# Two buffers of destination factors, a split copy of the sums, and row statistics on ScalarE in a graph-attention kernel

### Which function is being tuned?

```python
Wh = (h @ W).reshape(n, H, D)                                  # n=8192, H=4, D=64
e_i = jnp.einsum('nhd,hd->nh', Wh, a_i)
e_j = jnp.einsum('nhd,hd->nh', Wh, a_j)
e = jax.nn.leaky_relu(e_i[:, None, :] + e_j[None, :, :], 0.2)
e = jnp.where(mask, -jnp.inf, e + adj_bias[:, :, None])        # mask = (adj == 0)
alpha = jax.nn.softmax(e, axis=1)
out = jnp.einsum('ijh,jhd->ihd', alpha, Wh).reshape(n, H * D)
x = _layernorm(x + jax.nn.elu(out), axis=-1)                   # layer 0
x = _layernorm(x + _L1_gnn_ref(x, adj, L1_gnn_H_v), axis=-1)   # layer 1
```

### What was edited?

The destination factors get two buffers instead of one, and the next supertile's are loaded at step 37 of the current one, all four heads after the gates of the supertile before. To pick the buffer by a constant, the loops of SyncE, GpSimd and ScalarE now hold two supertiles per turn (`halves`); those of VectorE and TensorE still hold one. The copy of the sums comes two steps earlier and in two parts: the numerators at step 2, after the last numerator product (`nums_done`), the denominators at step 3. For each row tile VectorE keeps only the reciprocal; the division is four ScalarE instructions with a per-row scale, mean and variance are three ScalarE instructions, and GpSimd's chain to the root is one instruction shorter. The size of the dynamic DMA scratch is set to 1024.

```diff
-        ab = sb("ab", [P, H, SUP])
+        ab = sb("ab", [P, 2, H, SUP])
...
-        ab_loaded = [sem(f"ab_loaded{h}") for h in range(H)]
-        ab_used, ab_freed, sums_copied, pool_passed = sem("ab_used"), sem("ab_freed"), sem("sums_copied"), sem("pool_passed")
+        ab_loaded = [sem(f"ab_loaded{b}") for b in range(2)]
+        sums_copied, pool_passed = sem("sums_copied"), sem("pool_passed")
+        nums_done = sem("nums_done")
...
-        eps_made, sp_passed = sem("eps_made"), sem("sp_passed")
+        r_made, sp_passed = sem("r_made"), sem("sp_passed")
...
+        SUMS_AT = (T % WR if T % WR else WR) - 2
...
+        def halves(eng, body):
+            for b in range(2):
+                body(b, b, b == 0, False)
+            with eng.Fori(1, NS // 2 - 1) as u:
+                for b in range(2):
+                    body(u * 2 + b, b, False, False)
+            for b in range(2):
+                body(NS - 2 + b, b, False, b == 1)
...
-            def load_ab(s):
+            def load_ab(s, b):
+                gate(sp, at_act, (s - 1) * T, sp_passed)
+                gate(sp, at_pool, (s - 1) * T, sp_passed)
...
-                    if h == H - 1:
-                        gate(sp, at_pool, s * T, sp_passed)
-                    elif h >= HA:
-                        gate(sp, ab_freed, s, sp_passed)
-                    elif h == HA - 1:
-                        gate(sp, at_act, s * T, sp_passed)
-                    else:
-                        gate(sp, ab_used, (s - 1) * (HA - 1) + h + 1, sp_passed)
-                    sp.dma_start(ab[:, h, :], sh.a_dram[h:h + 1, bass.ds(s * SUP, SUP)].to_broadcast([P, SUP])
-                                 ).then_inc(ab_loaded[h], 16)
+                    sp.dma_start(ab[:, b, h, :], sh.a_dram[h:h + 1, bass.ds(s * SUP, SUP)].to_broadcast([P, SUP])
+                                 ).then_inc(ab_loaded[b], 16)
...
+                    if c == 2 * TOP_AT + 7 and not last:
+                        load_ab(s + 1, 1 - b)
...
-                if not last:
-                    load_ab(s + 1)
...
-            def normalise(s, it):
+            def reciprocals(s, it):
...
-                dve.reciprocal(r4[:, it % 2, :], back[:, D:D + P:P // H])
-                dve.drain()
-                dve.tensor_tensor(out=agg[:, it % 2, :].rearrange("p (h d) -> p h d", h=H),
-                                  in0=back[:, 0:D].rearrange("p (h d) -> p h d", h=H),
-                                  in1=r4[:, it % 2, :].unsqueeze(2).to_broadcast([P, H, DH]), op=ALU.mult).then_inc(agg_made, 1)
-            def stats(s, it):
-                e = s * IT + it
-                need(dve, x1_made, e + 1)
-                need(dve, y_made, e + 1)
-                dve.bn_stats(st[:, :], y[:, it % 2, :])
-                dve.drain()
-                dve.bn_aggr(mv[:, it % 2, 0:2], st[:, :]).then_inc(mv_made, 1)
+                need(dve, agg_made, e)
+                dve.reciprocal(r4[:, it % 2, :], back[:, D:D + P:P // H]).then_inc(r_made, 1)
...
-                        for start, step in ((7, normalise), (19, stats)):
-                            if when(c, start) is not None:
-                                step(s - 1, when(c, start))
-            dve.sem_inc(agg_made, 1)
+                        if when(c, 7) is not None:
+                            reciprocals(s - 1, when(c, 7))
...
-            for it in range(IT + 1):
-                if it < IT:
-                    normalise(NS - 1, it)
-                if it >= 1:
-                    stats(NS - 1, it - 1)
+            for it in range(IT):
+                reciprocals(NS - 1, it)
...
         @block.gpsimd
         def _(pool):
-            def outer(s, c):
+            def outer(s, b, c):
+                if c == 0:
+                    gate(pool, ab_loaded[b], (s - b) * (8 * H) + 16 * H, pool_passed)
...
-                    if c == 0:
-                        gate(pool, ab_loaded[h], s * 16 + 16, pool_passed)
-                    last = pool.tensor_scalar(W[:, c % WR, h, :], ab[:, h, :], F.t[:, c, h:h + 1], 0.0, ALU.mult, ALU.add)
-                    if c == T - 1 and h < H - 1:
-                        last.then_inc(ab_freed, 1)
+                    last = pool.tensor_scalar(W[:, c % WR, h, :], ab[:, b, h, :], F.t[:, c, h:h + 1], 0.0, ALU.mult, ALU.add)
...
             def rstd(s, it):
...
-                need(pool, mv_made, s * IT + it + 1)
-                pool.tensor_tensor(out=mv[:, b, 1:2], in0=mv[:, b, 1:2], in1=eps[:, :], op=ALU.add)
+                gate(pool, mv_made, s * IT + it + 1, pool_passed)
+                pool.tensor_scalar(mv[:, b, 1:2], mv[:, b, 1:2], 1.0 / D, EPS, ALU.mult, ALU.add)
...
-                pool.tensor_tensor(out=mv[:, b, 3:4], in0=mv[:, b, 0:1], in1=mv[:, b, 2:3], op=ALU.mult)
-                pool.drain()
-                pool.tensor_scalar(mv[:, b, 3:4], mv[:, b, 3:4], -1.0, 0.0, ALU.mult, ALU.add).then_inc(rstd_made, 1)
+                pool.tensor_tensor(out=mv[:, b, 3:4], in0=mv[:, b, 0:1], in1=mv[:, b, 2:3], op=ALU.mult).then_inc(rstd_made, 1)
...
         @block.scalar
         def _(act):
-            def outer(s, c):
+            def outer(s, b, c):
+                if c == 0:
+                    need(act, ab_loaded[b], (s - b) * (8 * H) + 16 * H)
...
-                    if c == 0:
-                        need(act, ab_loaded[h], s * 16 + 16)
-                    last = act.activation(W[:, c % WR, h, :], ab[:, h, :], ACT.Copy, scale=F.t[:, c, h:h + 1])
-                    if c == T - 1 and h < HA - 1:
-                        last.then_inc(ab_used, 1)
+                    last = act.activation(W[:, c % WR, h, :], ab[:, b, h, :], ACT.Copy, scale=F.t[:, c, h:h + 1])
...
-            def copy_sums(s):
-                need(act, mm_done, s * T + T)
+            def copy_numerators(s):
+                need(act, nums_done, s + 1)
...
+            def copy_denominators(s):
+                need(act, mm_done, s * T + T)
...
+            def normalise(s, it):
+                e, b = s * IT + it, it % 2
+                need(act, low_made, e + 1)
+                need(act, r_made, e + 1)
+                for h in range(H):
+                    last = act.activation(agg[:, b, h * DH:(h + 1) * DH], back[:, h * DH:(h + 1) * DH], ACT.Copy, scale=r4[:, b, h:h + 1])
+                last.then_inc(agg_made, 1)
+            def stats(s, it):
+                e, b = s * IT + it, it % 2
+                need(act, y_made, e + 1)
+                act.activation(ex[:, b, :], y[:, b, :], ACT.Copy, accum_out=total[:, b:b + 1])
+                act.drain()
+                act.activation(mv[:, b, 0:1], total[:, b:b + 1], ACT.Copy, scale=-1.0 / D)
+                act.drain()
+                act.activation(ex[:, b, :], y[:, b, :], ACT.Square, bias=mv[:, b, 0:1], accum_out=mv[:, b, 1:2]).then_inc(mv_made, 1)
...
-                    if c == T % WR and not first:
-                        copy_sums(s - 1)
+                    if c == SUMS_AT and not first:
+                        copy_numerators(s - 1)
+                    if c == SUMS_AT + 1 and not first:
+                        copy_denominators(s - 1)
...
-                        for start, step in ((15, elu_exp), (26, norm), (30, score)):
+                        for start, step in ((9, normalise), (15, elu_exp), (20, stats), (26, norm), (30, score)):
...
+            act.sem_inc(agg_made, 1)
...
-            copy_sums(NS - 1)
+            copy_numerators(NS - 1)
+            copy_denominators(NS - 1)
...
+                    normalise(NS - 1, it)
...
+                    stats(NS - 1, it - 1)
...
-                        pe.matmul(acc[h // 2][half, :], V[:, c, h, :], W[:, c % WR, h, :], start=(c == 0), stop=(c == T - 1))
+                        last = pe.matmul(acc[h // 2][half, :], V[:, c, h, :], W[:, c % WR, h, :], start=(c == 0), stop=(c == T - 1))
+                if c == T - 1:
+                    last.then_inc(nums_done, 1)
...
-    nc = _bacc.Bacc("TRN2", target_bir_lowering=False, num_devices=1)
+    nc = _bacc.Bacc("TRN2", target_bir_lowering=False, num_devices=1, dynamic_dma_scratch_size=1024)
```

More of the change, by code:

```diff
@@ L661, in fast_layer0 @@
         y = sb("y", [P, 2, D])
-        st, s1, eps = sb("st", [P, 6]), sb("s1", [P, 2]), sb("eps", [P, 1])
+        total, s1 = sb("total", [P, 2]), sb("s1", [P, 2])
         gT = [ctx.enter_context(nc.psum_tensor(f"l0_gT{i}", [P, 2, SUP], F32)) for i in range(2)]
@@ L729, in store_x1, with body @@
                 sp.dma_start(sh.x1_dram[bass.ds(s * SUP + it * P, P), :], y[:, it % 2, :]).then_inc(x1_stored[it % 2], 16)
-            def body(s, first, last):
+            def body(s, b, first, last):
                 for c in range(T):
@@ L744, in body @@
                             load_window(sp, R, adj, 0, w, R.loaded1)
-                if not last:
-                    load_ab(s + 1)
             for i in range(2):
                 sp.sem_inc(x1_stored[i], 16)
-            load_ab(0)
+            load_ab(0, 0)
```

(14 more changed lines are left out.)

### Where does the old version spend its time?

The page is one execution under the profiler, slowest core; times in us unless marked ns, Lnnn a source line. Parts: engine busy times, 40 slices in busy tenths (PEclk is TensorE's granted clock), DMA queues, the critical chain, the costliest instruction groups (busy, mean ns, idle before and its releaser), DMA issues. The chain is left out here.

```text
span 5124.4 us, 81652 instructions
## 1 busy us (share of the span) xinstructions
PE 4775.6 (93%) x25172; PEld 2385.4 (47%) x25172; DVE 4334.2 (85%) x3327; ACT 3912.3 (76%) x6270; POOL 2905.7 (57%) x3536
## 2 busy tenths in 40 slices
PE   6699999999999999999999999499999999999998
PEld 4122222222222222222222222288888888888887
DVE  5899999999999999999999999467777777777775
ACT  3678878878888888888878888367777777777775
POOL 0879889889889889889889889200000000000001
PEclk9899999999999999999999999799999999999999
DMA  8655555555554554554554554498888888888883
GB/s 208 127 100 96 105 99 96 106 99 95 107 98 92 108 100 90 108 102 89 107 104 89 106 105 85 82 200 163 162 165 161 161 158 162 163 160 166 162 161 62
DMA packets 616580, 628.82 MB, mean 123 GB/s; under 512 B 27648, under 2 KB 603776, under 8 KB 616064
## 3 DMA queue, kind: packets, MB, share of 16 engines
q1 hardware_dynamic: 616064, 622.60, 64.3%
HBM read 605.55 MB, written 16.92 MB: 121 GB/s over the span
## 5 line engine op out<-in xcount | busy, mean ns | idle before, releaser
L780 DVE SCALAR_TENSOR_TENSOR l_W<-l_W,l_gT 128x2048 f32<-128x2048 f32 x1024 | 2289.5, 2269 | 6.0 <-POOL l_W L848 3.4
L1018 PE MATMUL l_acc<-l_W,V 128*64 128x512 f32 x8192 | 1957.1, 611 | 199.1 <-ACT l_oT L956 118.9
L1311 PE MATMUL l_acc<-l_x,l_w 128*128 128x257 f32 x8192 | 1782.6, 381 | 44.6 <-DMA l_x<-x_dram 35.0
L1311 PEld LDWEIGHTS l_acc<-l_x,l_w 128*128 128x128 f32 x8192 | 1557.6, 190 | 269.7 <-issue 36.9
L929 ACT ACTIVATE l_W<-l_ab,fac_t 128x512 f32<-128x512 f32 x2048 | 1315.5, 710 | 403.4 <-PE l_den L1023 304.1
L848 POOL TENSOR_SCALAR l_W<-l_ab,fac_t 128x512 f32<-128x512 f32 x2048 | 1394.4, 698 | 236.4 <-PE l_den L1023 218.3
L1018 PEld LDWEIGHTS l_acc<-l_W,V 128*64 128x64 f32 x8192 | 529.1, 138 | 1567.4 <-issue 852.3
L1274 ACT ACTIVATE l_w<-l_at,neg_bound,hv 128x512 f32<-128x512 f32 x1024 | 777.7, 806 | 465.7 <-PE l_acc L1311 453.2
L856 POOL TENSOR_TENSOR adj_ring<-adj_ring,l_shown 128x1024 f32<-128x1024 f32 x512 | 1099.8, 2148 | 39.0 <-ACT adj_ring L943 38.5
L1212 DVE SCALAR_TENSOR_TENSOR l_w<-l_at,l_w 128x1024 f32<-128x1024 f32 x512 | 624.6, 1220 | 480.4 <-ACT l_w L1274 479.2
L1023 PE MATMUL l_den<-l_W,fac_z 128*32 128x512 f32 x8192 | 984.6, 598 | 0.0
(11 more groups left out here) (114 smaller groups left out, 1114.2 us busy)
## 6 DMA issues: line engine op xcount, KB each, us to landing
adj_ring<-in_adj_dram SPq DMA_DIRECT2D x1024, 512.0 KB, 9.0
f_first<-in_adj_dram SPq DMA_DIRECT2D x32, 512.0 KB, 7.3
l_ab<-a_dram SPq DMA_DIRECT2D x64, 256.0 KB, 4.9
f_x_in<-in_x_dram SPq DMA_DIRECT2D x64, 128.0 KB, 5.1
E<-in_x_dram SPq DMA_DIRECT2D x64, 128.0 KB, 10.6
x_dram<-l_y SPq DMA_DIRECT2D x64, 128.0 KB, 1.8
l_x<-x_dram SPq DMA_DIRECT2D x16, 512.0 KB, 16.1
l_xn<-x_dram SPq DMA_DIRECT2D x16, 512.0 KB, 11.5
```

The source lines that it names most:

```text
L780: dve.scalar_tensor_tensor(out=w, in0=w, scalar=1.0, in1=g.unsqueeze(1).to_broadcast([P, H, SUP]), op0=ALU.max, op1=ALU.mult).then_inc(w_m ...
L1018: pe.matmul(acc[h // 2][half, :], V[:, c, h, :], W[:, c % WR, h, :], start=(c == 0), stop=(c == T - 1))
L1311: mm = pe.matmul(acc[b][it][:, 0:D + 1], w[:, g % RING, h * SUP + it * P:h * SUP + (it + 1) * P], X1[:, c, :], start=(c == 0), stop=(c == ...
```

### How fast was the old version?

| what | value |
|---|---|
| time, median of 3 | 5119.93 us |
| the profiled execution: time, its span | 5126.08 us, 5124.4 us |
| busy over the span: TensorE, VectorE, ScalarE, GpSimd | 93%, 85%, 76%, 57% |
| VectorE product `W` (L780) | 1024 x 2269 ns |
| VectorE transpose `gT` (L770) | 512 x 1259 ns |
| ScalarE reading of an accumulated sum (L943) | 512 x 187 ns |
| ScalarE factor product (L929) | 2048 x 710 ns |
| GpSimd factor product (L848) | 2048 x 698 ns |
| GpSimd product with the sign (L856) | 512 x 2148 ns |
| TensorE numerators (L1018), idle before them | 1957.1 us busy, 199.1 us idle |
| of that idle time, until the copy of the sums (L956) | 118.9 us |

### What was expected?

VectorE was taken to bound layer 0. About 50 us left of 66 us of removed work, plus 5 us for the boundary, less 1 us for the tail, gave 5066 us, between 5035 and 5104.

### What happened to the run time?

Change in run time: -1.6%.

| | before | after |
|---|---|---|
| time, median | 5120.24 us (4 runs, 5119.78 to 5130.98) | 5040.72 us (4 runs, 5039.26 to 5042.88) |
| ratio | | 0.9841, 95% interval 0.9829 to 0.9853 |
| span of the profiled execution | 5124.4 us | 5039.1 us |

What follows compares the result with a forecast made beforehand.

Steps and rivals of the forecast that it cites:

- VectorE bounds layer 0, and TensorE mostly waits for it.: Layer 0: VectorE busy 31.41 and 31.44 us in 32 us stretches sets the pace; TensorE, full too, mostly waits for its products.
- Its pause at the boundary is put down to issue; its loop stays as it is, so the pause stays.: Supertile boundary: VectorE idles 4.24 us, put down to issue, not factors or copies; this was to stay.
- 60 x 1.1 = 66 us of work leave VectorE, a quarter is given back, 50 us remain.: Row tiles: division and two statistics instructions leave VectorE, 66 us; a quarter lost to ScalarE and GpSimd, about 50 us remain.
- ScalarE gets about 2.5 us per tile and does not break.: Row tiles on ScalarE: about 2.5 us more per tile, 10 us per supertile, with some 5 us free in 32.
- The strongest way to the slower side: ScalarE waits for GpSimd within each tile, passed on through the ring: 54 us more, 5174 us; chance of slower 0.08.
- The early load and the earlier copy are hidden by VectorE's pause: 5 us.: Supertile boundary: second factor buffer and earlier copies shorten waits that VectorE's pause mostly hides; 5 us gained.
- 1 us for the slower tail.: End of the work: a slower tail takes 1 us off the gain.

Runs made afterwards that it cites:

- the boundary alone: The kernel after with the row tiles' work put back on VectorE; two factor buffers, split copy and two-supertile loops stay: 5124.29 us, ratio 1.0007 to the kernel before.

### Why was the prediction right in its range and wrong about the pause?

The kernel went from 5120.2 to 5040.7 us. The prediction was 5066 us, between 5035 and 5104, faster: the time lies in the range, near its lower end. 54 us were forecast, 79.5 came.

**The main cause.** In layer 0 VectorE sets the pace, and it lost two things. Over 12 supertiles its work fell by 37.8 us, and its idle time by 30.0 us, because a pause of about 4.2 us at each turn of its loop disappeared. The pause went because the loop body became shorter: 309 instructions as built, where it had 332, while the place at which the loop begins stayed (261 instructions into VectorE's program, before 262). Shown: with 24 idle semaphore increments put back into that loop (333 instructions) the pauses returned, 13 of them, 52.9 us together, and the kernel took 5075.4 us, 34.7 us more. One extra VectorE instruction of 1.05 us per row tile, which restores the work and not the length, gave 5074.3 us, 33.5 us more, and no pause. With the work of the row tiles back on VectorE, which restores both, the kernel took 5124.3 us. Most of the gain could not be had without the early load of the factors: with the load back at the boundary the kernel took 5098.3 us, and with the row tiles' work moved alone, one factor buffer and the old copy, 5107.2 us.

**"VectorE bounds layer 0, and TensorE mostly waits for it."** Right: putting work or a pause back on VectorE alone made the kernel slower by 33.5 and 34.7 us. But the margin was thin. In the kernel after TensorE is busy 32.00 us of 32 in two stretches read, and GpSimd 31.22 in one of them.

**"Its pause at the boundary is put down to issue; its loop stays as it is, so the pause stays."** This is the step that failed. The loop construct stayed, but its body lost 23 instructions, and that was enough. In layer 0 of the kernel before, the waits of the transposes on issue came to 55.8 us in 12 times; in layer 0 of the kernel after there are none. The Trainium skill, page "Runtime: NRT & Kernel Launch", section "Instruction fetch mechanics", says that the sequencer holds two sequential pages of code and that a taken branch to a target outside them waits for a fetch. The trace agrees in kind: the pause comes only at the loop turn, and where it comes back in layer 0, the second instruction queue moves 187 packets instead of 126 in 12 turns, about five more per turn. The same section gives a page as 16 KiB or 256 instructions; this queue's packets are 8.2 KB each (2.23 MB in 272), those of the first queue 16.4 KB (3.98 MB in 243).

Length is not all, as layer 1 shows, which the change did not touch. VectorE's loop there has 347 instructions in every kernel. Where it begins 1110 instructions into VectorE's program, as in the kernel before, it turns without a pause; in the kernel after it begins 1038 in and pauses five times, 4.8 to 4.9 us each. So a longer body turned freely where a shorter one had paused, and the place matters too. An estimate with the 256 instructions that this section of the Trainium skill states: if between 175 and 194 further instructions stand ahead of VectorE's own, every loop that turned freely lies in two pages and every one that paused in three, in both layers of all eight kernels. That number was fitted to these cases and read nowhere, so this is a reading that fits, not one that was tested. The five pauses of layer 1 cost little: the time from the last copy of the denominators to the end is 1889.5 us with them, and 1888.2 us in the kernel with the 24 added increments, which has none.

**"60 x 1.1 = 66 us of work leave VectorE, a quarter is given back, 50 us remain."** The mechanism was right and the size too high. The removed instructions sum to 48.9 us over 48 tiles by their durations, but VectorE's busy time fell by 37.8 us, since an instruction often starts before the one ahead of it has ended: before, a division that started at 1144.62 us and took 0.42 us was followed by the transpose at 1144.97 us. What such work is worth beside the other engines was measured with the extra instruction: 33.5 us, not 50.

**"ScalarE gets about 2.5 us per tile and does not break."** Right, by the time that it spends on them. Four divisions take 0.93 us, the statistics from 1152.12 to 1153.58 us 1.46 us, together 2.4 us with the short gaps between them; its busy time rose by 86.2 us over 12 supertiles, 1.8 us per tile. One reading in this step was wrong: 96.2 us in 42 waits for GpSimd's root are 2.3 us per wait, but only 1.7 us per tile over the 55 tiles of that stretch. The strongest way to the slower side, in which these waits of ScalarE pass on to VectorE, did not come about: they fell from 96.2 to 66.2 us in the same stretch (600 to 3200 us). That this is because GpSimd's chain lost an instruction and ScalarE arrived later is argued, not shown. ScalarE has a new wait, 87.0 us in the whole run for VectorE's reciprocals, but what reached VectorE is ScalarE's gap at its own loop turn, now at every second boundary: 19.7 us in 5 waits.

**"The early load and the earlier copy are hidden by VectorE's pause: 5 us."** Right for the kernel as it was: both in place, with VectorE's loop and work as before, gave 5124.3 us, nothing. But as the pause went, so did the cover. In the kernel after the early load is worth 57.6 us and the earlier copy 11.9 us. The terms do not add: the row tiles' work alone gave 12 us, the boundary alone minus 4 us (inside the noise, 0.9997 to 1.0017), and both 79.5 us.

**"1 us for the slower tail."** From the last copy of the denominators to the end it is 1886.9 us before and 1889.5 us after, 2.6 us more, part of which may be the pauses of layer 1.

That the time still fell in the range was in part luck. The forecast counted 50 us for work that proved to be worth 33.5 us, and nothing for the pause, whose going brought 34.7 us and let the early load and the earlier copy count. The range reached down to 5035 us without a mechanism for the faster side.

### What carries over to other kernels?

A gap put down to issue at a loop turn can come from the fetching of the loop's code. It hangs on the length of the body and on where the loop begins in its engine's program: count both before and after a change, register and semaphore instructions too, look at the later loops of the same engine, and try the effect by adding idle instructions. A wait that costs nothing today can be the next limit: two parts that brought 12 us and nothing by themselves brought 79.5 us together, so a part should be judged in the kernel in which the neighbouring wait is gone. What an instruction on the limiting engine is worth is less than its duration where two other engines stand a few per cent below it: 1.05 us of work per tile cost 0.56 us here (33.5 us over 60 tiles).

### What did the runs show of the hardware that was not expected?

- VectorE's loop of layer 0, which begins 261 or 262 instructions into its program, turns without a pause with 309 instructions in its body (0.03 to 0.04 us between the products and the next transpose at a turn) and with 313 (no wait of a transpose put down to issue), and pauses about 4.2 us with 332 and 333.
- VectorE's loop of layer 1, with 347 instructions, turns without a pause where it begins 1110 instructions in, and pauses 4.8 to 4.9 us where it begins 1038 in. Its code did not change, only the code ahead of it.
- At each turn with a pause the second instruction queue moves about five packets of 8.2 KB more than at one without: 61 in 12 turns of layer 0, 24 in 5 turns of layer 1.
- The 24 semaphore increments per supertile cost nothing that can be seen away from the loop turn: pairs of steps stayed at 5.73 us.
- ScalarE's loop of two supertiles, 742 instructions, shows an idle stretch of 8.9 us at its turn, of which 4.03 us reach VectorE. The profile puts it down to TensorE's denominators there, and to issue in the kernel with the extra VectorE instruction (44.0 us in 5 times); the loop of one supertile before had 6.42 us put down to issue. That this too is the fetching of code is argued from VectorE's case, not shown.
